# Last stage: groups of two node tiles, two expert steps a slot, six gather buffers

### What is the reference?

```python
h = layernorm(x) @ weight                                    # an earlier stage, table h_tab
x = x + segment_sum(edge_weight[:, None] * h[src], dst) + bias

xf = layernorm(x)
idx = argmax(xf @ router_w.T + router_b)                     # one of 32 experts for each node
h = relu(xf @ W1[idx] + b1[idx])                             # 256 -> 64
x = x + relu(h @ W2[idx] + b2[idx])                          # 64 -> 256
```

### What was edited?

Groups have two node tiles (the first one still one), and every slot does two expert steps instead of one. There are six gather buffers instead of four. A group's output products go to one bank, and groups take the two banks by turns; four steps' hidden results are held instead of two. VectorE now builds a slot's one-hot matrices, then splits the hidden results and drains a finished group, and only then takes the lower part of the messages. The row buffers are four groups of two tiles instead of three of four.

```diff
-RING = 4
+RING = 6
...
+GS4 = 2
+NG4 = -(-NTILES // GS4)
+WIDTHS4 = (1,) + (GS4,) * (NG4 - 1)
+FIRST_TILE4 = tuple(itertools.accumulate(WIDTHS4, initial=0))
+ROW_RING = 4
+STEP_RING = 4
...
-            rows = sb4("n1_rows", [P, 3 * GS, D])
+            rows = sb4("n1_rows", [P, ROW_RING * GS4, D])
...
-            xnh = sb4("n1_xnh", [P, 2, F, W4], F32R)
-            xnl = sb4("n1_xnl", [P, 2, F, W4], F32R)
-            ohT = sb4("n1_ohT", [LO_ROW + 1, 2, W4], F32R)
+            xnh = sb4("n1_xnh", [P, 2, F, W2], F32R)
+            xnl = sb4("n1_xnl", [P, 2, F, W2], F32R)
+            ohT = sb4("n1_ohT", [LO_ROW + 1, 2, W2], F32R)
...
-            hrh = sb4("n1_hrh", [P, 2, W4], F32R)
-            hrl = sb4("n1_hrl", [P, 2, W4], F32R)
+            hrh = sb4("n1_hrh", [P, STEP_RING, W2], F32R)
+            hrl = sb4("n1_hrl", [P, STEP_RING, W2], F32R)
...
+            PACE4 = 2
+            FIRST = WIDTHS4[0] * U + AT_FFN
+            SLOTS = FIRST + NG4 * PAIRS // PACE4 + OUTPUT + 1
 
...
-            def step_at(s):
-
-                return s - FIRST if 0 <= s - FIRST < NG * PAIRS else None
+            def steps_at(s):
+
+                at = (s - FIRST) * PACE4
+                return range(at, at + PACE4) if 0 <= at < NG4 * PAIRS else ()
...
-            def out_tile(k):
-                return bank[4 + k // 2][:, (k % 2) * D:(k % 2) * D + D]
+            def out_tile(g, k):
+                return bank[4 + g % 2][:, k * D:k * D + D]
...
-                return (t + GS - WIDTHS[0]) // GS
+                return (t + GS4 - WIDTHS4[0]) // GS4
...
+                for g in range(NG4 + ROW_RING - 1):
+                    if g < NG4:
                         if g:
                             wait_apart(sp, s_accin, g * 16)
-                        if g >= 3:
-                            wait_apart(sp, s_st, (g - 2) * 16)
+                        if g >= ROW_RING:
+                            wait_apart(sp, s_st, (g - ROW_RING + 1) * 16)
                         sp.dma_start(group_rows(g), tile_rows(acc_tab[1][0], g)).then_inc(s_accin, 16)
...
-                    if g >= 2:
-                        wait_apart(sp, s_y, FIRST_TILE[g - 1])
-                        sp.dma_start(tile_rows(out, g - 2), group_rows(g - 2)).then_inc(s_st, 16)
-                sp.wait_ge(s_st, 16 * NG)
+                    n = g - ROW_RING + 1
+                    if n >= 0:
+                        wait_apart(sp, s_y, FIRST_TILE4[n + 1])
+                        sp.dma_start(tile_rows(out, n), group_rows(n)).then_inc(s_st, 16)
+                sp.wait_ge(s_st, 16 * NG4)
...
-                    n = step_at(s - RELU)
-                    if n is not None:
-                        g, q = divmod(n, PAIRS)
-                        w = width(g) * P
+                    for n in steps_at(s - RELU):
+                        w = width(n // PAIRS) * P
                         act.wait_ge(s_h, n + 1)
-                        if n >= 2:
-                            act.wait_ge(s_used, n - 1)
-                        nc.scalar.activation(hrh[:, n % 2, 0:w], bank[n % 2][:, 0:w], ACT.Relu).then_inc(s_r, 1)
+                        if n >= STEP_RING:
+                            act.wait_ge(s_used, n - STEP_RING + 1)
+                        nc.scalar.activation(hrh[:, n % STEP_RING, 0:w], bank[n % 2][:, 0:w], ACT.Relu).then_inc(s_r, 1)
...
                 def hidden(n):
                     g, q = divmod(n, PAIRS)
                     w = width(g) * P
+                    if n == 0:
+                        pe.wait_ge(s_selc, 7)
+                        pe.wait_ge(s_wsplit, 3)
                     if q == 0:
-                        pe.wait_ge(s_oht, FIRST_TILE[g + 1])
-                        pe.wait_ge(s_xsplit, FIRST_TILE[g + 1])
+                        pe.wait_ge(s_oht, FIRST_TILE4[g + 1])
+                        pe.wait_ge(s_xsplit, FIRST_TILE4[g + 1])
                     if n >= 2:
                         pe.wait_ge(s_rl, n - 1)
...
                 def outputs(n):
                     g, q = divmod(n, PAIRS)
+                    if n == 0:
+                        pe.wait_ge(s_wsplit, 6)
                     if q == 0:
-                        if g:
-                            pe.wait_ge(s_y, FIRST_TILE[g])
+                        if g >= 2:
+                            pe.wait_ge(s_y, FIRST_TILE4[g - 1])
                         for k in range(width(g)):
...
                     pe.wait_ge(s_rl, n + 1)
                     for k in range(width(g)):
-                        hi_r, lo_r = hrh[:, n % 2, k * P:(k + 1) * P], hrl[:, n % 2, k * P:(k + 1) * P]
-                        nc.tensor.matmul(out_tile(k), hi_r, w2h[:, q, :], start=False, stop=False,
+                        hi_r, lo_r = hrh[:, n % STEP_RING, k * P:(k + 1) * P], hrl[:, n % STEP_RING, k * P:(k + 1) * P]
+                        nc.tensor.matmul(out_tile(g, k), hi_r, w2h[:, q, :], start=False, stop=False,
                                          skip_group_check=True)
...
                 for s in range(SLOTS):
                     if s < EGROUPS:
                         edges(s)
-                    n = step_at(s - OUTPUT)
-                    if n is not None:
+                    for n in steps_at(s - OUTPUT):
                         outputs(n)
-                    n = step_at(s)
-                    if n is not None:
-                        if n == 0:
-                            pe.wait_ge(s_selc, 7)
-                            pe.wait_ge(s_wsplit, 6)
+                    for n in steps_at(s):
                         hidden(n)
...
-                def messages(s):
+                def one_hot(s):
...
+
+                def lower_messages(s):
                     dve.wait_ge(s_hi, s + 1)
                     nc.vector.tensor_tensor(mlo[:, s % 2, :, :], got[:, s % RING, :, :],
...
-                messages(0)
+                one_hot(0)
+                lower_messages(0)
                 for s in range(SLOTS):
-                    n = step_at(s - OUTPUT - 1)
-                    if n is not None and n % PAIRS == PAIRS - 1:
-                        g = n // PAIRS
-                        dve.wait_ge(s_used, n + 1)
-                        for k in range(width(g)):
-                            at = row(FIRST_TILE[g] + k)
-                            nc.vector.scalar_tensor_tensor(at, out_tile(k), 0.0, at, ALU.max, ALU.add).then_inc(s_y, 1)
                     if s + 1 < EGROUPS:
-                        messages(s + 1)
-                    n = step_at(s - RELU)
-                    if n is not None:
+                        one_hot(s + 1)
+                    for n in steps_at(s - RELU):
                         w = width(n // PAIRS) * P
                         dve.wait_ge(s_r, n + 1)
-                        if n >= 2:
-                            dve.wait_ge(s_used, n - 1)
-                        nc.vector.scalar_tensor_tensor(hrl[:, n % 2, 0:w], bank[n % 2][:, 0:w], 0.0,
-                                                       hrh[:, n % 2, 0:w].bitcast(F32),
+                        if n >= STEP_RING:
+                            dve.wait_ge(s_used, n - STEP_RING + 1)
+                        nc.vector.scalar_tensor_tensor(hrl[:, n % STEP_RING, 0:w], bank[n % 2][:, 0:w], 0.0,
+                                                       hrh[:, n % STEP_RING, 0:w].bitcast(F32),
                                                        ALU.max, ALU.subtract).then_inc(s_rl, 1)
+                    for n in steps_at(s - OUTPUT - 1):
+                        if n % PAIRS == PAIRS - 1:
+                            g = n // PAIRS
+                            dve.wait_ge(s_used, n + 1)
+                            for k in range(width(g)):
+                                at = row(FIRST_TILE4[g] + k)
+                                nc.vector.scalar_tensor_tensor(at, out_tile(g, k), 0.0, at, ALU.max, ALU.add).then_inc(s_y, 1)
+                    if s + 1 < EGROUPS:
+                        lower_messages(s + 1)
```

More of the change, by code:

```diff
@@ L1817, in lent @@
                 return flat if len(shape) == 1 else flat.rearrange("p (a b) -> p a b", b=shape[1])
+            W2 = GS4 * P
             w1h = sb4("n1_w1h", [P, F, EXPERTS1 * HID1], F32R)
@@ L1884, in build @@
             LOAD_ORDER = (0, 1, 2, 5, 3, 4)
-            fill = flat[2][0:LO_ROW + 1, 2 * W4:3 * W4]
+            fill = flat[2][0:LO_ROW + 1, 2 * W4:2 * W4 + W2]
             b2s = flat[2][0:EXPERTS1, 3 * W4:3 * W4 + D]
@@ L1892, in build @@
             RELU, OUTPUT, AHEAD = 1, 2, 2
-            FIRST = WIDTHS[0] * U + AT_FFN
-            SLOTS = FIRST + NG * PAIRS + OUTPUT + 1
+            PACE4 = 2
+            FIRST = WIDTHS4[0] * U + AT_FFN
+            SLOTS = FIRST + NG4 * PAIRS // PACE4 + OUTPUT + 1
             def edges_end(t):
@@ L1903, in tile_at @@
                 return t if r == 0 and 0 <= t < NTILES else None
-            def step_at(s):
-                return s - FIRST if 0 <= s - FIRST < NG * PAIRS else None
```

(45 more changed lines are left out.)

### What does the profiler show before the change?

One profiled execution on the slowest core, in us unless ns is written; L12 is line 12 of the kernel. 1 busy time (PEld: TensorE's weight loads), 2 busy tenths in 40 slices (PEclk: granted clock), 3 DMA queues, 4 the chain that ended last, 5 costly groups with the idle time before them and its releaser, 6 DMA issues. The chain is left out here.

```text
span 3134.8 us, 51092 instructions
## 1 busy us (share of the span) xinstructions
PE 2669.2 (85%) x17781; PEld 2391.9 (76%) x17781; DVE 2083.4 (66%) x3782; ACT 2052.3 (65%) x4125; POOL 2027.9 (65%) x1692
## 2 busy tenths in 40 slices
PE   5799827899999999999999982578888888889889
PEld 5789826788888888888888862567778787778788
DVE  8889745677776777677677543655666666666662
ACT  4477546787887888788788643556666665666651
POOL 0455457777777777677777005877777777777760
PEclk9999957899999999999999995679999999999999
DMA  2143453233232323322332004333333333333320
GB/s 70 7 94 68 101 158 117 86 91 95 86 94 92 95 83 93 93 88 92 95 96 82 19 14 139 100 96 93 105 108 105 106 105 107 93 107 107 108 83 14
DMA packets 159242, 280.89 MB, mean 90 GB/s; under 512 B 42474, under 2 KB 107778, under 8 KB 158722
## 3 DMA queue, kind: packets, MB, share of 16 engines
q0 software_dynamic: 87808, 207.48, 23.2%
q1 hardware_dynamic: 70884, 68.48, 7.0%
q10 hardware_dynamic: 288, 1.61, 0.1%
HBM read 240.67 MB, written 36.77 MB: 89 GB/s over the span
## 5 line engine op out<-in xcount | busy, mean ns | idle before, releaser
L1313 POOL DMA_INDIRECT f_got<-h_tab,list_cols x784 | 965.2, 1231 | 353.8 <-issue 199.8
L1956 POOL DMA_INDIRECT n_got<-h_tab,edge_cols x784 | 893.4, 1140 | 238.6 <-issue 202.7
L2072 PE MATMUL bank<-n_mhi,n_hot 128*128 128x256 f32 x1168 | 330.4, 315 | 220.1 <-DMA n_got<-h_tab,edge_cols 151.0
L1583 DVE TENSOR_TENSOR f_hlo<-edge_cols,f_hhi 128x1024 fp32r<-128x1024 f32 (+1 forms) x208 | 241.9, 1163 | 329.3 <-ACT f_hhi L1392 329.3
L2072 PEld LDWEIGHTS bank<-n_mhi,n_hot 128*128 128x128 f32 x1168 | 239.9, 205 | 267.7 <-DMA n_got<-h_tab,edge_cols 182.3
L2000 ACT ACTIVATE n_got<-n_got,edge_cols 128x256 f32<-128x256 f32 x784 | 334.3, 501 | 137.8 <-DMA n_got<-h_tab,edge_cols 137.2
L1387 ACT ACTIVATE edge_cols<-bank,f_shf,f_scl 128x512 f32<-128x512 f32 (+1 forms) x416 | 296.0, 746 | 149.6 <-PE bank L1304 131.4
L1469 PE MATMUL bank<-f_mhi,f_hot 128*128 128x256 f32 x1168 | 329.9, 313 | 62.6 <-DVE f_mlo L1577 61.9
L2019 ACT ACTIVATE n_hrh<-bank 128x512 fp32r<-128x512 f32 (+1 forms) x208 | 119.1, 573 | 394.5 <-PE bank L2092 394.5
L1365 ACT ACTIVATE f_got<-f_got,list_cols 128x256 f32<-128x256 f32 x784 | 332.7, 496 | 67.2 <-DMA f_got<-h_tab,list_cols 67.1
L1470 PE MATMUL bank<-f_mlo,f_hot 128*128 128x256 f32 x1168 | 317.8, 303 | 0.0
(11 more groups left out here) (318 smaller groups left out, 7439.1 us busy)
## 6 DMA issues: line engine op xcount, KB each, us to landing
f_got<-h_tab,list_cols POOLq DMA_INDIRECT x784
n_got<-h_tab,edge_cols POOLq DMA_INDIRECT x784
n_rows<-acc_tab SPq DMA_DIRECT2D x12, 512.0 KB, 4.3
out_rows<-n_rows SPq DMA_DIRECT2D x12, 512.0 KB
edge_cols<-in_w SPq DMA_DIRECT2D x16, 256.0 KB, 3.1
acc<-in_x SPq DMA_DIRECT2D x4, 896.0 KB, 7.6
h_tab<-hbuf SPq DMA_DIRECT2D x7, 512.0 KB
acc_tab<-base SPq DMA_DIRECT2D x7, 512.0 KB, 3.4
```

What stands on the lines that cost most here:

```text
L1313: nc.gpsimd.indirect_dma_start(got[:, s % RING0, u, :], None, h_tab[0], bass.IndirectOffsetOnAxis(gidx0[:, s * U + u:s * U + u + 1], 0), b ...
L1583: nc.vector.tensor_tensor(hlo[l][:, :, 0:w], rl[:, :, 0:w], hhi[l][:, :, 0:w].bitcast(F32), ALU.subtract).then_inc(s_lo[l], 1)
L1956: nc.gpsimd.indirect_dma_start(got[:, s % RING, u, :], None, h_tab[1], bass.IndirectOffsetOnAxis(gidx[:, s * U + u:s * U + u + 1], 0), bou ...
L2072: nc.tensor.matmul(tile_bank(t), lhs, mhi[:, s % 3, u, :], start=begins, stop=False)
```

### How fast was the old version?

| | before |
|---|---|
| median of the runs | 3148.05 us (3136.19 to 3149.7) |
| the profiled execution | 3136.52 us, span 3134.8 us |
| PE busy | 2669.2 us (85%) |
| DVE busy | 2083.4 us (66%) |
| ACT busy | 2052.3 us (65%) |
| POOL busy | 2027.9 us (65%) |
| chain that ended last, by engine | PE 11%, DVE 9%, issue 8%, POOL 5%, DMA 5% |
| granted clock of TensorE, mean | 0.932 |

### Did it help?

New time over old: 1.0076, so slower.

| | before | after |
|---|---|---|
| median, 10 runs each | 3139.7 us | 3163.9 us |
| lowest to highest | 3136.19 to 3149.7 us | 3158.35 to 3171.56 us |
| the profiled execution | 3136.52 us, span 3134.8 us | 3173.89 us, span 3172.1 us |

The change makes the kernel slower: the ratio is 1.0076 (95% interval 1.0062 to 1.009), about 24 us.

What follows compares the result with a forecast made beforehand. GpSimd, issuing the gathers, was taken as the bound, with the change acting on the tail. The sum was 3,148 - 23.8 (eight slots) - 1 (last drain and store) + 1 (earlier work), about 3,124 us, range 3,098 to 3,146 us.

Steps and rivals of the forecast that it cites:

- GpSimd's gathers set the pace of the stage: Middle of the last stage: GpSimd, issuing gathers, is the bound, busy 631.4 us and idle 170.7 us; TensorE follows.
- eight slots of the tail: End of the last stage: last outputs come in slot 212 instead of 220, at 2.97 us a slot, saving 23.8 us.
- the last drain and store: End of the kernel: they cover two tiles instead of four, saving about 1 us.
- half-wide matmuls would cost the same: Tail slots: twice as many hidden matmuls of half the columns should cost the same, 2.97 us a slot.
- six buffers would bring nothing: Middle of the last stage: no free gather buffer is missing, so six instead of four should speed nothing up.
- the eight slots' work done earlier: Slots 19 to 26, granted clock about 0.73: TensorE's idle time takes the saved slots' work, losing 1 us at most.
- Its base: The time before the change, 3,148 us, from which the forecast's savings were subtracted.
- the gather at 1.43 us: Middle of the last stage: 1.43 us a gather including idle time, 5.73 us a slot of four.
- 0.14 us more a slot: VectorE in the last stage: 0.69 us for 512 columns, 0.42 us for 256; 0.14 us more a slot, with slack.
- VectorE's new order lengthens the gathers' issue: Strongest way to a slower kernel: 784 gathers, 103 ns longer each, would add 81 us, giving 3,205 us.
- all slower outcomes: Whole kernel: chance 0.08 for slower, against 0.72 for faster and 0.2 for the same.

Runs made afterwards that it cites:

- all four other kernels: After, lower part directly behind one-hot: 3113.26 us; before, lower part behind the split: 3183.2 us; after, four buffers: 3165.43 us; after, one-SBUF-input lower part: 3092.16 us.

### Why was the prediction wrong?

**The steps that held.** The prediction said that GpSimd's gathers set the pace of the stage, and they did: their pauses are 238.6 us before and after, and the change of the time is the change of their durations and of the tail. It said that eight slots of the tail would go, 23.8 us, and about 1 us of the last drain and store; the tail fell from 94.6 us to 70.1 us, by 24.5 us. It said that half-wide matmuls would cost the same; a slot of the tail takes 3.0 us in both. It said that six buffers would bring nothing; with four buffers put back the kernel took 3165.43 us against 3163.9 us. It allowed a loss of 1 us for the eight slots' work done earlier; none is seen, as the gathers' pauses are unchanged. Its base was 3,148 us, the median of three runs; ten runs give 3139.7 us, which shifts the number and decides nothing.

**The step that failed.** The sum took the gather at 1.43 us, and so the slot at 5.73 us, as fixed: it said that VectorE would work 0.14 us more a slot, "in an engine with slack", and counted nothing for it. But only 1.01 us of a gather's busy time of 1.14 us is what it takes when nothing holds it. The rest, 0.13 us on average before, is time in which the gather is held by a VectorE operation that was running when it started. That depends on where VectorE's operations stand in time, and the change moved one: the lower part of the messages went from directly behind the one-hot matrices to behind two splits, which wait for ScalarE and TensorE. The gathers' mean went from 1,140 to 1,205 ns, and 784 of them took 51.7 us more. Less the 24.5 us of the tail, that is 27 us in the two traces; the medians differ by 24 us.

**The main cause** is thus the place of that one operation in VectorE's order. With it put back directly behind the one-hot matrices and everything else of the change kept, the kernel took 3113.26 us, a ratio of 0.9891 to before, with gathers of 1,134 ns. With that one move alone made in the kernel before, it took 3183.2 us, a ratio of 1.0111, with gathers of 1,199 ns.

The prediction named this way to a slower kernel, that VectorE's new order lengthens the gathers' issue, with 103 ns a gather and 3,205 us, and it gave all slower outcomes a chance of 0.08. The mechanism was that one, with 65 ns. What it would have taken to weigh it rightly was in the trace of before: from 2,100 to 2,900 us the gathers' durations are 1.01 or 1.02 us in two thirds of the cases and up to 2.07 us in the rest, and each long one starts under a one-hot operation or a lower part. In three slots of four of the kernel before these two stand back to back, and this keeps the loss small. A gather that is held by the first one ends late, and the next one then starts just behind the end of the second, as at 2,113 us of that trace (1.92 us, then 1.01 us, 0.05 us behind that end). Of 103 such pairs 90 held a gather under the one-hot operation and none under the lower part; a pair cost 0.37 us. The other 37 pairs of the same stretch were apart and cost 0.71 us each, and the 133 of the kernel after, all apart, 0.72 us.

By an estimate from these figures, all 196 pairs of the stage at 0.37 or 0.71 us by their kind come to about 90 us before, and at 0.72 us each to about 141 us after: 51 us more, as measured. What isn't settled is why a single hold is as long as it is. The landing of the gathers sets when VectorE starts and VectorE sets how long they are held, so the two keep a phase, and the runs show it only for the orders that were tried.

### What carries over to other kernels?

Where GpSimd's indirect DMAs set the pace, VectorE's order is on the critical path even if VectorE is idle a third of the time: count how many gathers start under an operation of the kind that holds them (in these kernels those with two SBUF inputs, a cast and a `tensor_scalar`), and what is left of it then. Try such operations directly behind each other, with those that read PSUM elsewhere. This paid here because the second one ended 0.05 us before the gather behind the held one began; with other lengths it has to be measured. If a row's mean is well above its shortest instances (here 1.14 us against 1.01 us), ask what the difference is before taking the mean as fixed. A change of several parts should be timed with its reordering separate from its restructuring: here the restructuring alone gave 0.9891 of the time before, and the reordering on top of it 1.0076 / 0.9891 = 1.019.

### What did the runs show of the hardware?

- An indirect DMA of GpSimd that starts while VectorE runs an operation with two SBUF inputs is held until about 0.12 us before that operation's end, and then takes its 1.01 us. This gives the duration within 0.06 us for all 257 such gathers before and for 268 of 270 after. With these operations the gather's start is what counts: 0.02 us before the operation there is no delay (1.01 us), 0.07 us behind its start there is all of it (2.04 us).
- The other way round there is no such hold: VectorE's lower part of the messages takes 1.22 us whether a gather is running when it starts (175 cases before) or not (21).
- Operations of VectorE that read PSUM as one of two inputs don't hold a gather: of more than 100 gathers that started under a split alone in the kernel before, and more than 70 after, none took longer than 1.02 us.
- An operation with one SBUF input can hold a gather or not. A `tensor_scalar` of 128x1024 (0.81 us when no gather is running at its start, up to 1.03 us when one is) held 140 gathers that began under it by the same rule, and by up to 0.32 us also 21 that began 0.11 to 0.40 us ahead of it; those that began in about its first 0.14 us weren't held. A cast of 65x2048 held one (1.97 us). The statistics operation of 128x256 held none of 42.
- The hold is not seen as idle time. It is inside the gather's own duration, so the idle time ahead of the gathers was 238.6 us in before, after and all four other kernels, while their mean duration went from 1,112 to 1,205 ns.
